# Feed-forward halves one slot sooner on one ring of PSUM banks, and two weight subtractions moved to GpSimd

## What was changed

The eight parts of the first two pairs stand at half slots 146 to 155 in place of 148 to 158. They get their banks from the ring of turns: the first part counts as one more turn (`("half", 0)`) and waits for the turn four places before it, and the others wait for the maxima or for the transposed maxima as they come to their banks. Near the end of attention the transposition of the last group's maxima stands in the second half of its slot and not in the first (`maxima_at`). Of the six subtractions that make `wal`, the fifth and sixth (pieces 4 and 5) go from VectorE to GpSimd, so that VectorE keeps only piece 3; on GpSimd the rounding of piece 5 goes ahead of `features_lo`, and its subtraction stands behind it. The waits of the parts on `wa_lo` follow from that.

```diff
@@ -49,7 +49,6 @@
 RING = 3
 TURN_BANKS = (3, 4, 5, 7)
 ACC = ((0, 1), (OB, LB))
-FF_BANKS = (3, 4, 5, 7)
 STORED = 2
 LAST = NG - 1
 Q_PARTS, K_PARTS = (0, 1, 0), (0, 0, 1)
@@ -60,10 +59,10 @@
 
 WA_LOAD_AT = ((1, 9), (1, 17), (2, 13), (2, 17), (3, 1), (3, 5))
 WEIGHTS_AT = (4, 9, 17)
-WA_LO_AT = (4, 9, 13)
+WA_LO_AT = 4
 WB_LOAD_AT = (10, 19)
 
-FF_FIRST_AT = (148, 150, 151, 152, 154, 155, 156, 158)
+FF_FIRST_AT = (146, 147, 148, 150, 151, 152, 154, 155)
 
 PE_AT = {"turn 2": -5, "turn 3": -1, "by feature 1": 5, "turn 4": 5, "by feature 2": 7, "project 0": 13,
          "project 1": 13, "features 01": 19, "features 2": 20, "tile A": 21, "tile B": 21, "tile C": 21}
@@ -103,6 +102,11 @@
     if len(heads) == 1:
         return [("smax", heads[0], pair)]
     return [("smax", heads[pair], qt) for qt in range(HT)] if heads else []
+
+
+def maxima_at(i):
+
+    return 1 if i > SLOTS - 2 * GH else MAXIMA_AT
 
 
 def maxima_group(i):
@@ -378,7 +382,7 @@
     for i in range(SLOTS):
         for pair in range(2):
             turns += smax_at(i, pair)
-            if pair == MAXIMA_AT and maxima_group(i):
+            if pair == maxima_at(i) and maxima_group(i):
                 turns.append(("maxima", maxima_group(i)))
             for q, at in ways(i, pair):
                 turns += [("turn", NG * q + g) for g in range(STORED, NG) if at == PE_AT[f"turn {g}"] and q < 3]
@@ -386,6 +390,7 @@
                 turns += [("project", HT * q + t) for t in range(HT) if at == PE_AT[f"project {t}"]]
                 turns += [("features", 2 * q + c) for c in range(2) if at == PE_AT[("features 01", "features 2")[c]]]
                 turns += [("tile", f"q{q}{w}") for w in "ABC" if at == PE_AT["tile " + w] and q < 2]
+            turns += [("half", 0)] * (2 * i + pair == FF_FIRST_AT[0])
     turn_of = {t: n for n, t in enumerate(turns)}
 
     def turn_bank(*turn):
@@ -469,7 +474,7 @@
 
     def ff_bank(k, side):
 
-        return FF_BANKS[(2 * k + (1 - side)) % len(FF_BANKS)]
+        return TURN_BANKS[(turn_of["half", 0] + (0, 2, 3, 1)[(2 * k + (1 - side)) % 4]) % len(TURN_BANKS)]
 
     block = es.enter_context(nc.Block())
 
@@ -667,12 +672,14 @@
                 if f == 0 and parts[0] == 0:
                     pe.wait_ge(*lo_done(3 + r, 1))
                     pe.wait_ge(*lo_done(3 + r, 2))
-                if k == 0 and parts[0] == 0:
-
-                    pe.wait_ge(wa_lo[0], 3)
-                    pe.wait_ge(wa_lo[1], 3)
-                    pe.wait_ge(smax_used, 2 * SLOTS)
-                    pe.wait_ge(mt_evac, GROUPS)
+                if k == 0 and side:
+
+                    pe.wait_ge(wa_lo[0], 3 if parts[0] == 0 else 5)
+                    pe.wait_ge(wa_lo[1], 1)
+                if k == 0 and side and parts[0] == 0:
+                    pe.wait_ge(*turn_wait("half", 0))
+                if k < 2 and parts[0] == 0 and (k or not side):
+                    pe.wait_ge(*((smax_used, 2 * SLOTS) if k == 0 or side else (mt_evac, GROUPS)))
                 if k >= 2:
                     pe.wait_ge(gate_ready if side else u_ready, k - 1)
                 cols = slice(side * F + f * P, side * F + f * P + P)
@@ -1106,8 +1113,8 @@
                     smax(h, qt)
                 for q, at in ways(i, pair):
                     next_half(q, at)
-            if p == 3 and l in WA_LO_AT:
-                wa_part(3 + WA_LO_AT.index(l))
+            if p == 3 and l == WA_LO_AT:
+                wa_part(3)
         for f in range(MC):
             k = f
             dve.wait_ge(gate_ready, k + 1)
@@ -1248,13 +1255,16 @@
             if q == 2:
                 wa_rest(2)
                 wa_round(4)
+                wa_rest(4)
             if q == 3:
                 break
             norm(1 + q)
             normalize(1 + q)
+            if q == 2:
+                wa_round(5)
             features_lo(1 + q)
             if q == 2:
-                wa_round(5)
+                wa_rest(5)
             if q < 2:
                 stack(pool, f"q{q}A", 0, (1,))
                 stack(pool, f"q{q}B", 0)
```

## The computation

```python
h1 = _ln(x, n1_g, n1_b)
x = _attn(h1, h1, q1, k1, v1, o1_w, o1_b, heads) + x
h2 = _ln(x, n2_g, n2_b)
x = _attn(h2, context, q2, k2, v2, o2_w, o2_b, heads) + x
h3 = _ln(x, n3_g, n3_b)
proj = h3 @ ff_w1 + ff_b1
a, g = jnp.split(proj, 2, axis=-1)
ff = a * jax.nn.gelu(g, approximate=False) @ ff_w2 + ff_b2
return ff + x
```

## Where the time went without the edit

| | value |
|---|---|
| time, median of 3 | 276.86 us |
| the profiled execution: its time | 275.83 us |
| the profiled execution: span of its slowest core (core 1) | 274.2 us |
| spans of cores 0 to 7 | 273.7, 274.2, 268.7, 268.9, 268.9, 267.8, 273.9, 273.6 us |
| mean granted TensorE clock of cores 0 to 7 | 0.956, 0.938, 0.975, 0.968, 0.968, 0.968, 0.937, 0.944 |
| busy on core 1 | TensorE 241.8 us (88%), VectorE 172.9 (63%), ScalarE 157.4 (57%), GpSimd 96.3 (35%) |

### Profiler output for the unedited kernel

The page is one execution under the profiler, slowest core; times in us unless marked ns, Lnnn a source line. Parts: engine busy times, 40 slices in busy tenths (PEclk is TensorE's granted clock), DMA queues, the critical chain, the costliest instruction groups (busy, mean ns, idle before and its releaser), DMA issues.

```text
span 274.2 us, 6575 instructions; the slowest of 8 cores (267.8 to 274.2 us)
## 1 busy us (share of the span) xinstructions
PE 241.8 (88%) x1895; PEld 175.9 (64%) x1895; DVE 172.9 (63%) x330; ACT 157.4 (57%) x304; POOL 96.3 (35%) x109
## 2 busy tenths in 40 slices
PE   0289997999989999989999988978999999899995
PEld 0267775664545675556585555544675898899994
DVE  6884458788879977978977978992000467442122
ACT  8555333888877568877578866673325456203321
POOL 7556600203030228022239763260100068443222
PEclk9999999599999999999999999995555999999999
DMA  7999905000110035210004652143200000010001
GB/s 192 283 337 305 368 14 115 3 20 24 25 45 2 22 99 165 63 76 4 22 22 146 190 165 60 58 143 70 91 0 2 0 0 2 1 50 4 0 1 50
DMA packets 12698, 22.23 MB, mean 81 GB/s; under 512 B 3656, under 2 KB 7192, under 8 KB 12664
## 3 DMA queue, kind: packets, MB, share of 16 engines
q1 hardware_dynamic: 11848, 19.57, 23.5%
q0 software_dynamic: 816, 2.23, 2.5%
HBM read 12.08 MB, written 1.74 MB: 50 GB/s over the span
## 4 chain that ended last, share of the span: by engine, by line
PE 71%; DVE 12%; issue 7%; ACT 4%; DMA 4%; DVEq 0%; POOL 0%; ACTq 0%; SPq 0%; POOLq 0%
PE ps L682 14%; PE ps L550 13%; PE ps L582 11%; PE ps L317 10%; PE ps L563 8%; DVE nm L990 7%; PE ps L740 6%; PE ps L595 3%; DMA craw<-ctx_t 2%; PE ps L603 2%; ACT pr L815 1%; PE ps L521 1%; DVE xn_start L964 1%; PE ps L499 1%; DMA sums<-onraw 1%
## 5 line engine op out<-in xcount | busy, mean ns | idle before, releaser
L990 DVE TENSOR_REDUCE nm<-ps 128x1 f32<-128x512 f32 x160 | 102.0, 682 | 20.4 <-PE ps L550 19.2
L815 ACT ACTIVATE pr<-ps 128x512 f32<-128x512 f32 x160 | 88.0, 600 | 34.2 <-PE ps L563 31.8
L563 PE MATMUL ps<-qs,ks 64*128 64x256 f32 x320 | 71.9, 332 | 0.9 <-ACT pr L815 0.9
L550 PE MATMUL ps<-ks,qs 63*128 63x512 f32 x160 | 63.9, 462 | 1.4 <-DVE nm L990 1.3
L563 PEld LDWEIGHTS ps<-qs,ks 64*128 64x128 f32 x320 | 48.2, 200 | 9.5 <-issue 8.6
L582 PE MATMUL ps<-pr,v 128*17 128x256 f32 x640 | 47.2, 419 | 0.0
L550 PEld LDWEIGHTS ps<-ks,qs 63*128 63x128 f32 x160 | 28.1, 189 | 24.2 <-issue 23.2
L682 PE MATMUL ps<-h,wah 128*128 128x256 f32 x200 | 41.2, 300 | 0.9 <-DVE wal L1069 0.9
L682 PEld LDWEIGHTS ps<-h,wah 128*128 128x128 f32 x200 | 32.5, 200 | 3.5 <-issue 3.5
L682 PE MATMUL ps<-h,wal 128*128 128x256 f32 x120 | 26.6, 291 | 0.0
L582 PEld LDWEIGHTS ps<-pr,v 128*17 128x17 f32 x640 | 15.7, 102 | 16.0 <-issue 4.9
(11 more groups left out here) (127 smaller groups left out, 347.2 us busy)
## 6 DMA issues: line engine op xcount, KB each, us to landing
war<-wa SPq DMA_DIRECT2D x6, 640.0 KB, 4.3
wbr<-wb SPq DMA_DIRECT2D x2, 800.0 KB, 4.9
outs<-onraw SPq DMA_DIRECT2D x8, 128.0 KB, 2.3
qs<-sq POOLq DMA_DIRECT2D x8, 128.0 KB, 2.4
wqk1r<-wqk SPq DMA_DIRECT2D x3, 320.0 KB, 9.1
qs<-sq SPq DMA_DIRECT2D x7, 128.0 KB, 2.4
ks<-sq_v SPq DMA_DIRECT2D x3, 256.0 KB, 5.5
ks<-sq_pr SPq DMA_DIRECT2D x3, 256.0 KB, 2.9
```

The lines of the kernel that those rows point to most:

```text
L550: nc.tensor.matmul(ps[:, turn_bank("smax", i, qt), :], qs[rows_of(h, STACK), h // 2, toks], keys_of(p)[0][rows_of(h, STACK), h // 2, :], s ...
L563: ins = nc.tensor.matmul(ps[:, scores_bank(i, pair), (kt % 2) * HALF:(kt % 2) * HALF + HALF], keys_of(p)[0][rows_of(h, ROWS), h // 2, kt * ...
L815: nc.scalar.activation(pr_pairs[pair][:, i % ring, :, :].rearrange("p k n -> p (k n)"), ps[:, scores_bank(i, pair), :], ACT.Exp, scale=SCA ...
L990: nc.vector.tensor_reduce(nm[:, G % 2, qt, row:row + 1], ps[:, turn_bank("smax", i, qt), :], AX_X, ALU.max, negate=True).then_inc(smax_use ...
```

## On the chip

The edit cost 0.73% of the run time.

The changed kernel takes 278.17 us (median of 21), the kernel before 276.07 us on the same occasions (median of 21): a ratio of 1.0073, 95% interval 1.0048 to 1.0097. It is slower by 0.7%, where 263 us were forecast. Some executions of any kernel run in a slower state of the chip; the ratios and their intervals here compare the other executions alone, while a median counts all, so the two can differ. The profiled execution of the kernel after took 278.0 us; its slowest core is core 2 with a span of 276.3 us, against 274.2 us before. The spans of its cores are 275.1, 271.2, 276.3, 274.1, 273.8, 275.6, 272.1 and 274.9 us.

What follows compares the result with a forecast made beforehand. TensorE bounds the kernel, with waits followed by a low clock: span 274.2 us less some 3 and 11.6 us gives about 259.6, plus 1.6 makes 261; likeliest 263 us as any core may fall, 8 in 10 between 258 and 273.5.

Steps and rivals of the forecast that it cites:

- TensorE bounds the stretch, it waits for VectorE before the first part, and the waits are followed by a low clock: Around the first feed-forward part TensorE idles 1.48 and 0.90 us for VectorE, then runs at clock 0.50 to about 213 us.
- Two subtractions leave VectorE, the first of them brings the maxima forward, and GpSimd pays 2.9 us for each and is idle enough: Before the last maxima, subtractions of 1.48 and 1.55 us leave VectorE; GpSimd, idle enough, pays about 2.9 us per piece.
- Some 3 us go from the path: Around the first feed-forward part, TensorE's waits of 1.48 and 0.90 us and part of the maxima's delay go.
- half a microsecond for that wait: At the second feed-forward part: only it may wait for the last weight piece from GpSimd, about half a microsecond.
- With the gaps filled there is no low stretch, worth 11.6 us beside the 3 us, and a span of about 259.6 us: After the first part, about 27 us at half clock would take about 15.4 us, 11.6 us less; span from 274.2 us.
- If the clock falls for the full 27 us, about 273 us: After the first part, some core still falls to half clock for the full 27 us; only 3 us stay gained.
- the strongest way to no gain, leftover waits and earlier parts, about 277 us: Waits for sixth weight piece or maxima drop one core's clock later, as long; earlier halves delay attention's end; about 277 us.

## Looking back

### Why the prediction was wrong

The prediction was 263 us, a gain of 5%; the kernel takes 278.17 us, 0.7% more than before. The main cause: GpSimd's last weight subtraction (2.91 us) meets VectorE's feature subtraction on the chain to TensorE's first feed-forward part and stops it for its whole length (3.12 us in place of 0.94 us). A gap of 1.59 us on TensorE stays, and around it the granted clock still falls to 0.50, for 17.1 to 27.3 us on all eight cores of the profiled execution. With GpSimd made to wait until VectorE's subtraction was done, and nothing else changed, the kernel took 0.9599 of the time before (interval 0.955 to 0.9648), 265.3 to 267.2 us. With VectorE then made late again by 2.48 us of added reductions, it took 277.62 us.

Point by point:

- *TensorE bounds the stretch, it waits for VectorE before the first part, and the waits are followed by a low clock.* Right. With VectorE alone made late, a gap of 1.29 us brought the low clock back on seven of eight cores of the profiled execution and cost 277.62 - 266.65 = 11 us of time.
- *Two subtractions leave VectorE, the first of them brings the maxima forward, and GpSimd pays 2.9 us for each and is idle enough.* This step failed. The length was right for the last one (2.91 us; the other took 4.13 us) and GpSimd had the time, but the cost fell on VectorE: it lost 3.12 - 0.94 = 2.18 us to the collision. And of the 1.48 us that left VectorE ahead of the last maxima only 0.46 us arrived: counted from its three reductions around the statistics, the feature subtraction began after 181.70 - 174.65 = 7.05 us before and after 183.62 - 177.03 = 6.59 us in the changed kernel. VectorE had a short wait for TensorE there, and one of its casts took 0.73 us beside a GpSimd feature subtraction, where it had taken 0.28 us. So the last maxima came 1.73 us later, not sooner. The Trainium skill says it in "SBUF — State Buffer", section "Who interferes with whom": a VectorE instruction with two inputs in SBUF contends with a GpSimd instruction that reads SBUF, and not with one that only writes it. The traces agree in both halves: 3.12 us beside GpSimd's subtraction, 0.42 us beside GpSimd's memset of the same 128x1280 tile, and 0.42 us with GpSimd held back.
- *Some 3 us go from the path.* They did not. Before, TensorE's gaps around the first part were 1.48 and 0.90 us on the slowest core; after, 1.59 us, and a new idle time of 4 - 3.53 = 0.47 us between 208 and 212 us, where the last scores have no feed-forward part between them any more. That leaves 0.3 us. No part waited for the last weight piece, which GpSimd had done at 183.55 + 2.91 = 186.46 us, ahead of the first part at 187.61 us; the forecast had allowed half a microsecond for that wait.
- *With the gaps filled there is no low stretch, worth 11.6 us beside the 3 us, and a span of about 259.6 us.* The mechanism held, but its condition was not met. Where the gap was gone, with the extra wait on GpSimd, seven cores had spans of 259.5 to 263.7 us and no low stretch there. The sum was somewhat too large even for that kernel: it gained 277.74 - 266.65 = 11.1 us, not 14.6 us.
- *If the clock falls for the full 27 us, about 273 us; the strongest way to no gain, leftover waits and earlier parts, about 277 us.* A leftover wait for the maxima is what happened. The chances were 0.13 for a time within 1%, where 1.0073 lies, and 0.05 for a larger loss. It was priced too low because what makes the maxima late, two engines that read the same memory, was not among the rivals.

Why it is slower and not equal is shown only in part. A core that stays low for 27.3 us takes as long as before (99.0 and 99.6 us from VectorE's three reductions to the end before, 98.8 to 99.8 us after), but two cores of the profiled execution did so before and seven after, and the slowest core sets the time. Cores reach that place at different times (173.3 to 177.0 us after), by differences from before the changed stretch. With seven long cores the one that comes last is among them: the slowest one after came to its three reductions at 177.03 us, the slowest before at 174.65 us, and these 2.4 us are more than the spans differ by (276.3 against 274.2 us).

With only the last four parts spread to the end of attention, and the same gap of 1.6 us, the low stretch was 13.7 to 20.5 us and the time 275.85 us, a ratio of 0.999 (0.9941 to 1.0038). This points to the early end of the feed-forward parts as what makes the low stretch long. It rests on one kernel, which did not run beside the changed one and whose interval nearly touches that of the change (1.0048 to 1.0097), and why the clock comes back sooner there was not settled.

### What to carry to other kernels

Work moved to an idle engine is free only if it doesn't meet the critical one in memory: compare the length of every instruction of the critical engine beside the moved work with its length alone. One wait that lets the short critical instruction go first was worth 4.7% here (ratio 0.9599 against 1.0073). And where TensorE sits near full load, price the last small gap by the clock behind it: closing a part of it was worth almost nothing here, closing all of it was worth 11 us. Not every gap has that price: one of 1.08 us some 17 us earlier was followed by the half clock on few cores and for 3.4 us only.

### What the runs showed of the hardware

- In the profiled executions a gap of 1.59 us on TensorE came with the half clock (1.2 GHz) on eight cores of eight, and one of 1.29 us, with a second of 0.67 us behind it on some cores, on seven of eight. With the parts earlier and both subtractions left on VectorE, gaps of about 0.37 and 1.22 us came with it on seven of eight too. A gap of 0.51 us some 7 us before the first part did not, on fifteen cores without the larger gap. The Trainium skill's page "TensorE: Matmul & The Clock Gate" tells, in the section "A second HAM failure mode: psum-queue depth-cycling", of frequent short idle times between groups of matmuls that make the clock go back and forth. These traces agree with the fall after a short idle time, but show no back and forth around the first part: the clock fell there once and rose once.
- The size of a gap alone does not decide. TensorE has a gap of 1.07 to 1.11 us near 170 us in every kernel here, on 55 cores of the eight profiled executions; the half clock followed within 1.3 us on six of them, for 3.4 us each time, and on none in the kernel before. Why these cores recover at once and those around the first part do not stays open.
- The low stretch can far outlive the gap: it lasted from 10.2 to 27.3 us in one execution of the kernel before, and on that execution's core 1 TensorE was busy in all of the 18 us from 193 to 211 us at 0.50.
- The collision works in both directions. The GpSimd subtraction that met VectorE's own weight subtraction (169.30 us, 1.49 us long) took 4.13 us, where the last one took 2.91 us. The 1.22 us between them are close to the 1.35 us for which VectorE's subtraction still ran when GpSimd's began.
- Even before, the feature subtraction was not alone: 0.94 us beside GpSimd's feature subtractions, 0.42 us without them.
